# Attention heads taken in fours instead of pairs, on one core of Trainium2

## The chip, the cores and the metric

The kernel runs on one core of a Trainium2 chip. The metric is device time in microseconds (us) of one launch. Engines are named as in the profile: PE is TensorE's matmul, PEld its weight load, DVE is VectorE, ACT is ScalarE, POOL is GpSimd, SP is SyncE. PSUM has eight banks (`bank[0]` to `bank[7]`) of 128 partitions by 512 floats.

## The reference

One transformer layer with modulation: attention, then a mixture of eight experts. The input has 2 batches of 512 tokens, 256 features; attention has 16 heads of size 16. Only the attention matters here.

```python
logits = einsum('bnth,bnsh->bnts', q, k)
logits = _cross_head_proj(logits, pre_qw1, pre_qw2, pre_kw1, pre_kw2, pre_qdd, pre_kdd)
logits = where(mask, logits, finfo.min)
probs = softmax(logits, axis=-1)
probs = _cross_head_proj(probs, post_qw1, post_qw2, post_kw1, post_kw2, post_qdd, post_kdd)
o = einsum('bnts,bnsh->bnth', probs, v)

def _cross_head_proj(inputs, qw1, qw2, kw1, kw2, qdd, kdd):
    h_q = einsum('bnts,btin->btsi', inputs, qw1)
    out = inputs + einsum('btsi,btin->bnts', h_q, qw2)
    h_k = einsum('bnts,bsin->btsi', inputs, kw1)
    out = out + einsum('btsi,bsin->bnts', h_k, kw2)
    out = out + inputs * transpose(qdd)[..., None] + inputs * transpose(kdd)[..., None, :]
```

Each head's logits are a product of queries and keys, plus two mixing terms that come through all heads with weights of the query row (two of them, R = 2) and two with weights of the key row. The probabilities are mixed in the same way, so sums over heads with query weights and with key weights are needed of them.

## The kernel before

All matrices are float32. A batch is cut into TI = 4 query tiles of 128 rows. Query tile `t` sees `128(t+1)` keys (causal), key tile `s` is seen by `512-128s` queries.

Ahead of the loop over heads, `HQ` (query-side mix) and `HK` (key-side mix) of all heads are worked out. The loop then takes heads in pairs: `PAIRS` = 8 per batch, each with 4 steps, `STEPS` = 32 per batch. Step `u` is tile `t = u % 4` of pair `q = u // 4`. Each engine has its own written order over `u`, and semaphores tie them together:

- ACT `products(u)` writes `HQ[0]` times a weight into the two logits banks of the step (banks 0, 1 or 2, 3 in turn; this seed is later added to), and `HQ[1]` times a weight into an SBUF buffer `ZT`.
- PE `logits(u)` adds the scores. Queries and keys of a head fill 32 partitions, so the two heads of a pair are in two of the four 32-row groups of the array, in `QCg` and `KCg`, which SP loads by DMA for each pair (`load_rows`). Then it adds, for each key tile up to `t` and both r, `HK` times a diagonal matrix `DG` (the key-side mix, made by POOL `diagonals`), and the mask.
- DVE `logits(u)` adds `ZT`, takes the minimum of each row and writes to `XH`. ACT `exponentials(u)` makes the exponentials and their sums. DVE `sums_inverted` and POOL `sum_weights` make the reciprocals, the weights `w1r` and the scaled identity `RD_T`. DVE `query_sums` adds `XH` times `w1r` into `Hp`, twice per head.
- `T_LAG` = 5 steps later PE `transposes` turns the tiles of `XH` (a product with `RD_T`) into banks 4 and 5, ACT `transposed` copies them to `PTS`, DVE `key_sums` adds them with weights into `Hk`, twice per head. One step later PE `values` multiplies with `VK` (32 columns per head, so two of four 32-column groups) into bank 6 or 7, by turns of four heads.
- After each four heads PE `own_transposes`, with a copy by ACT (`own_copied`) ahead of it, and DVE `own_outputs` behind it, give these heads' own outputs.

After the loop of a batch, PE L1275, L1287 and on turn the sums into values (`sums_transposes`, `sums_values`). The loop runs twice, once for each batch. The experts follow.

The order on PE within a step is `logits(u)`, `transposes(u-5)`, `values(u-6)`. On ACT it is `products(u+1)`, `transposed(u-5)`, `exponentials(u)`. On DVE it is `sums_inverted(u-1)`, `logits(u)`, `key_sums(u-5)`, `query_sums(u-1)`.

## Time and profile before

| | |
|---|---|
| three runs | 683.77, 689.19, 689.08 us (median 689.08) |
| profiled execution | 682.28 us, span from first to last instruction 680.5 us |
| PE, DVE, ACT, POOL busy | 603.0, 492.1, 340.8, 178.3 us |
| mean granted TensorE clock | 0.949 of full speed |
| loop over heads, batch 0 | from 104.2 us to 288.0 us |
| loop over heads, batch 1 | begins at 354.2 us |

The profiled execution has 1.8 us outside its span. An engine's busy share of the whole span mixes stages; the loop over heads has its own shares, in the rows below.

### The profile page before, as it was taken

The numbers are of one execution on the slowest core, as the hardware profiler recorded it, in microseconds if no ns is written. First come the engines' busy times: TensorE is split into PE (matmuls) and PEld (weight loads), VectorE is DVE, ScalarE is ACT, GpSimd is POOL, SyncE is SP. The second block draws the span as 40 slices with busy tenths as digits, with TensorE's granted clock in tenths as the row PEclk, the third lists the DMA queues.
The fourth block names the chain that finished last, engine by engine and source line by source line (L and its number), as shares of the span: only waits on it lengthen the run. The fifth ranks groups of instructions, "written<-read, shape, count | busy, mean of one in ns | idle before, by whom it ended". The sixth has DMA issues, their size and how long they took to land.

```text
span 680.5 us, 11500 instructions
## 1 busy us (share of the span) xinstructions
PE 603.0 (89%) x3788; PEld 453.3 (67%) x3788; DVE 492.1 (72%) x1269; ACT 340.8 (50%) x879; POOL 178.3 (26%) x290
## 2 busy tenths in 40 slices
PE   3999999899999998786988999999997785979990
PEld 1787657787787876475857878777775464646650
DVE  5444973889999999755766799999999647634434
ACT  2445628776768665210638577667782211313320
POOL 1000443333343323101424333333332002351104
PEclk9899998899999999899899999999998997689995
DMA  8200010000000000000023020000000430022214
GB/s 293 82 2 0 1 32 1 16 17 17 16 2 18 16 2 1 0 1 0 17 68 98 7 63 16 18 16 11 7 2 0 131 104 0 8 94 63 77 47 132
DMA packets 20474, 25.45 MB, mean 37 GB/s; under 512 B 3296, under 2 KB 16352, under 8 KB 20416
## 3 DMA queue, kind: packets, MB, share of 16 engines
q1 hardware_dynamic: 18928, 20.66, 10.1%
q0 software_dynamic: 1488, 4.07, 2.0%
q8 instruction: 31, 0.51, 0.3%
q14 instruction: 27, 0.22, 0.1%
HBM read 14.49 MB, written 6.03 MB: 30 GB/s over the span
## 4 chain that ended last, share of the span: by engine, by line
PE 77%; DVE 11%; issue 3%; DMA 2%; ACT 2%; POOL 2%; SPq 1%; POOLq 0%; DVEq 0%; ACTq 0%
PE bank L1217 23%; PE bank L1229 10%; PE bank L1209 7%; PE bank L1242 5%; PE bank L1376 4%; PE bank L1287 3%; PE bank L1292 3%; PE bank L1180 3%; PE bank L1169 2%; PE bank L1101 2%; PE bank L1392 2%; PE bank L1158 2%; DVE late L912 2%; PE bank L1110 2%; DVE early L900 1%
## 5 line engine op out<-in xcount | busy, mean ns | idle before, releaser
L1217 PEld LDWEIGHTS bank<-DG,HK 128*128 128x128 f32 x1280 | 156.9, 196 | 29.5 <-issue 22.1
L1217 PE MATMUL bank<-DG,HK 128*128 128x128 f32 x1280 | 171.2, 287 | 0.0
L912 DVE SCALAR_TENSOR_TENSOR late<-bank,W,late 128x512 f32<-128x512 f32 (+3 forms) x256 | 129.0, 546 | 13.2 <-ACT PT L650 2.9
L471 POOL TENSOR_TENSOR w1r<-W,rsum 128x4 f32<-128x4 f32 x64 | 12.9, 202 | 243.9 <-DVE rsum L889 243.9
L463 POOL TENSOR_TENSOR DG<-ident,W 128x512 f32<-128x512 f32 x64 | 72.0, 1131 | 8.3 <-DVE big L823 8.3
L628 ACT ACTIVATE bank<-HQ,W 128x128 f32<-128x128 f32 (+3 forms) x128 | 61.8, 513 | 19.1 <-PE bank L1196 19.1
L650 ACT ACTIVATE PT<-bank 128x512 f32<-128x512 f32 (+1 forms) x64 | 31.4, 491 | 79.6 <-PE bank L1229 79.2
L900 DVE SCALAR_TENSOR_TENSOR early<-big,w1r,early 128x128 f32<-128x128 f32 (+3 forms) x128 | 66.0, 556 | 1.1
L1209 PE MATMUL bank<-KCg,QCg 32*128 32x128 f32 (+3 forms) x256 | 52.2, 482 | 7.9 <-ACT Y L630 3.6
L1209 PEld LDWEIGHTS bank<-KCg,QCg 32*128 32x128 f32 x256 | 19.7, 183 | 33.8 <-issue 33.6
L641 ACT ACTIVATE big<-big,rowmin 128x128 f32<-128x128 f32 (+3 forms) x64 | 35.2, 552 | 7.0 <-DVE rowmin L879 7.0
L1030 DVE SCALAR_TENSOR_TENSOR Y<-Y,bank 128x256 f32<-128x256 f32 x23 | 9.7, 421 | 38.6 <-ACT Y L702 38.6
L448 POOL COPY late<-big 128x256 f32<-128x256 f32 x8 | 4.7, 588 | 121.9 <-issue 63.4
L900 DVE SCALAR_TENSOR_TENSOR early<-X,w1r,early 128x128 f32<-128x128 f32 (+3 forms) x64 | 34.8, 584 | 0.0
L900 DVE SCALAR_TENSOR_TENSOR early<-late,w1r,early 128x128 f32<-128x128 f32 (+3 forms) x64 | 32.5, 549 | 1.1
L650 ACT ACTIVATE big<-bank 128x384 f32<-128x384 f32 (+1 forms) x64 | 22.9, 377 | 16.0 <-PE bank L1229 14.1
L707 ACT ACTIVATE hT<-bank 128x256 f32<-128x256 f32 x23 | 8.8, 384 | 41.5 <-PE bank L1383 41.5
L676 ACT ACTIVATE hT<-bank 128x256 f32<-128x256 f32 x8 | 3.1, 384 | 52.2 <-PE bank L1298 52.2
L630 ACT ACTIVATE X<-HQ,W 128x128 f32<-128x128 f32 (+1 forms) x64 | 28.6, 494 | 0.0
L941 DVE TENSOR_TENSOR ou<-bank,W 128x256 f32<-128x256 f32 x16 | 6.0, 420 | 30.8 <-PE bank L1292 30.8
L1218 PE MATMUL bank<-mask_b,ident_b 128*128 128x128 bf16 x128 | 28.3, 221 | 0.0
L1376 PE MATMUL bank<-big,O 128*128 x60 | 28.2, 593 | 0.0
(229 smaller groups left out, 1269.4 us busy)
## 6 DMA issues: line engine op xcount, KB each, us to landing
QCg<-QC SPq DMA_DIRECT2D x16, 128.0 KB, 2.2
KCg<-KC SPq DMA_DIRECT2D x16, 128.0 KB, 2.3
big<-in_gate_w SPq DMA_DIRECT2D x8, 256.0 KB, 3.7
big<-in_up_w SPq DMA_DIRECT2D x8, 256.0 KB, 3.9
big<-in_down_w SPq DMA_DIRECT2D x8, 256.0 KB, 5.0
slots_in<-late SPq DMA_DIRECT2D x1, 1920.0 KB, 11.9
DG<-slots_in POOLq DMA_DIRECT2D x15, 128.0 KB, 2.3
slots_out<-PT SPq DMA_DIRECT2D x15, 128.0 KB, 1.7
```

The costliest lines, as they stand in the source:

```text
L463: pool.tensor_tensor(DG[:, q % 2, s, :, :, :], bc(bc(ident[:, :], 1, 2), 1, R), bc(w2, 3, P), ALU.mult).then_inc(pair_ready, 1)
L628: act.activation(bank[u % 2 * 2 + j][:, 0:P * (t + 1)], HQ[:, 0, TRI[t]:TRI[t + 1]], ACT.Copy, scale=weight(b * TI + t, 0, 2, 2 * q + j))
L630: ins = act.activation(ZT[u % 2][j][:, 0:P * (t + 1)], HQ[:, 1, TRI[t]:TRI[t + 1]], ACT.Copy, scale=weight(b * TI + t, 0, 3, 2 * q + j))
L641: act.activation(x, x, ACT.Exp, bias=rowmin[:, t, j:j + 1], scale=-1.0, accum_out=rowsum[:, t, j:j + 1]).then_inc(exp_done, 1)
L650: act.activation(PTS[u % 2][j][:, 0:P * (TI - s)], bank[4 + j][:, 0:P * (TI - s)], ACT.Copy).then_inc(pt_ready, 1)
L900: ins = dve.scalar_tensor_tensor(hp, XH[q % 2][j][:, TRI[t]:TRI[t + 1]], w1r[:, t, r, j:j + 1], hp, ALU.mult, ALU.add)
L912: ins = dve.scalar_tensor_tensor(hk, bank[4 + j][:, 0:P * (TI - s)], weight(b * TI + s, 3, r, 2 * q + j), hk, ALU.mult, ALU.add)
L1209: pe.matmul(bank[u % 2 * 2 + j][:, 0:P * (t + 1)], QCg[row:row + 32, P * t:P * (t + 1)], KCg[row:row + 32, 0:P * (t + 1)], start=False, st ...
L1217: pe.matmul(bk[:, s * P:(s + 1) * P], HK[:, r, off:off + P], DG[:, p, s, r, j, :], start=False, stop=False, skip_group_check=True)
L1229: mm = pe.matmul(bank[4 + j][:, (t - s) * P:(t - s + 1) * P], XH[q % 2][j][:, TRI[t] + s * P:TRI[t] + (s + 1) * P], RD_T[q % 2][t][:, j, : ...
L1242: mm = pe.matmul(bank[6 + g % 2][col:col + 32, P * s:T], VK[:, s, 2 * q + j, :, :].rearrange("p u h -> p (u h)"), PTS[u % 2][j][:, 0:P * ( ...
L1376: mm = pe.matmul(bank[n % 2][:, :], src[:, c, :], w[:, c, :], start=(c == 0), stop=(c == KT - 1))
```

## The change

Heads are taken in fours: `G` = 4 groups per batch, `STEPS` = 16 steps per batch, each step with four heads. The number of products, additions and copies of each kind stays. What changes:

- Scores: PE `scores(u)` issues the four heads' products one behind the other, in the four row groups, into four banks, and waits until all four are seeded. The two heads' products of two steps before become four in one. `values(u)` issues four heads in four column groups, all into bank 6, and waits for all four copies. It now stands at the head of a step, ahead of `scores`.
- Five logits banks (0, 1, 2, 3, 7) in a ring by head, instead of two pairs. ACT's `seed(h)` and `term(h)` are separate and are issued 5 and 4 heads ahead. Bank 7 is so no longer there for the values, and `values` of the next four heads waits until `own_outputs` of the last has read bank 6.
- `T_LAG` becomes 4 steps of four heads, `V_LAG` 5: transpositions and key sums of a head run a whole group (16 head steps) behind its logits, where before they ran 5 steps of two heads (10 head steps) behind.
- Per head, PE alternates `transposes(u-4, j)` and `key_terms(u, j)`; DVE alternates `logits(u, j)`, `key_sums(u-4, j)`, `query_sums(u-1, j)`; ACT alternates `transposed`, `exponential`, `seed`, `term`.
- `load_rows` brings all 128 partitions once for four heads, after the first head of the step before has its logits. The diagonals of key tile 0 have two buffers (`DG0`), the others one. POOL's `value_factors` come after all steps.

In the diff, old lines are left out (they are in the listing above); in `XH`, `ZT`, `PTS`, `rowmin`, `rowsum`, `rsum`, `w1r` and `RD_T` there are now four heads' places instead of two times two.

```diff
+STEPS = G * TI
+LOGIT_BANKS = (0, 1, 2, 3, 7)
+T_LAG, V_LAG = 4, 5
 STACKS = (0, 2, 1, 4, 3)
...
+def logit_bank(h):
+    return bank[LOGIT_BANKS[h % len(LOGIT_BANKS)]]
...
+    def load_rows(b, g):
+        U = b * STEPS + g * TI
+        after(sp, logit_mm, 4 * (U - 1) + 1)
         for dst, src in ((QCg, QC), (KCg, KC)):
...
+        def diagonals(g, p, s):
+            U = b * STEPS + g * TI
+            after(pool, logit_mm, 4 * (U if s > 0 else U - TI))
+            w2 = weights_of(b * TI + s)[:, 1, 2:4, 4 * g + 2 * p:4 * g + 2 * p + 2]
+            pool.tensor_tensor(DG[:, p, s, :, :, :] if s > 0 else DG0[g % 2][:, p, :, :, :], bc(bc(ident[:, :], 1, 2), 1, R), bc(w2, 3, P), ALU.mult).then_inc(pair_ready, 1)
+        def sum_weights(u, p):
+            t, g = at(u)
             U = b * STEPS + u
+            heads, js = slice(4 * g + 2 * p, 4 * g + 2 * p + 2), slice(2 * p, 2 * p + 2)
+            pool.wait_ge(rsum_ready, 2 * U + p + 1)
+            after(pool, hp_added, 4 * (U - TI) + 2 * p + 2)
+            pool.tensor_tensor(w1r[:, t, :, js], weights_of(b * TI + t)[:, 2, 0:2, heads],
+                               bc(rsum[:, t, js], 1, R), ALU.mult).then_inc(w1r_ready, 1)
+            after(pool, pt_mm, 4 * (U - TI) + 2 * p + 2)
+            pool.tensor_tensor(RD_T[t][p], bc(ident[:, :], 1, 2), bc(rsum[:, t, js], 2, P), ALU.mult).then_inc(rd_ready, 1)
...
+                sum_weights(u - 1, 1)
+            if u < STEPS and (t < TI - 1 or g + 1 < G):
+                for p in range(2):
+                    diagonals(*((g, p, t + 1) if t < TI - 1 else (g + 1, p, 0)))
+            if u < STEPS:
+                sum_weights(u, 0)
+        for i in range(TI * R):
+            value_factors(i)
...
+        def seed(h):
+            t, g = at(h // 4)
+            after(act, logit_read, 4 * b * STEPS + h - len(LOGIT_BANKS) + 1)
+            act.activation(logit_bank(4 * b * STEPS + h)[:, 0:P * (t + 1)], HQ[:, 0, TRI[t]:TRI[t + 1]], ACT.Copy, scale=weight(b * TI + t, 0, 2, 4 * g + h % 4)).then_inc(seed_ready, 1)
+        def term(h):
+            t, g = at(h // 4)
+            after(act, logit_read, 4 * b * STEPS + h - 3)
+            act.activation(ZT[h % 4][:, 0:P * (t + 1)], HQ[:, 1, TRI[t]:TRI[t + 1]], ACT.Copy, scale=weight(b * TI + t, 0, 3, 4 * g + h % 4)).then_inc(term_ready, 1)
+        def exponential(u, j):
+            t, g = at(u)
             U = b * STEPS + u
+            after(act, rsum_ready, 2 * (U - TI) + j // 2 + 1)
+            x = XH[j][:, TRI[t]:TRI[t + 1]]
+            act.wait_ge(logit_read, 4 * U + j + 1)
+            act.activation(x, x, ACT.Exp, bias=rowmin[:, t, j:j + 1], scale=-1.0, accum_out=rowsum[:, t, j:j + 1]).then_inc(exp_done, 1)
+        def transposed(u, j):
+            s, g = at(u)
+            act.wait_ge(pt_mm, 4 * (b * STEPS + u) + j + 1)
+            act.activation(PTS[j][:, 0:P * (TI - s)], bank[4 + j % 2][:, 0:P * (TI - s)], ACT.Copy).then_inc(pt_ready, 1)
...
+        for h in range(len(LOGIT_BANKS)):
+            seed(h)
+        for h in range(4):
+            term(h)
+        for u in range(STEPS + V_LAG):
+            if u >= V_LAG and (u - V_LAG) % TI == TI - 1:
+                own_copied((u - V_LAG) // TI)
+            for j in range(4):
+                if 0 <= u - T_LAG < STEPS:
+                    transposed(u - T_LAG, j)
+                if u < STEPS:
+                    exponential(u, j)
+                    h = 4 * u + j
+                    if h + len(LOGIT_BANKS) < 4 * STEPS:
+                        seed(h + len(LOGIT_BANKS))
+                    if h + 4 < 4 * STEPS:
+                        term(h + 4)
...
+        def logits(u, j):
+            t, g = at(u)
             U = b * STEPS + u
+            h = 4 * U + j
+            dve.wait_ge(logit_mm, h + 1)
+            dve.wait_ge(term_ready, h + 1)
+            after(dve, hp_added, h - 4 * TI + 1)
+            dve.sem_inc(dve_step, 1)
+            dve.tensor_tensor_reduce(out=XH[j][:, TRI[t]:TRI[t + 1]], in0=logit_bank(h)[:, 0:P * (t + 1)], in1=ZT[j][:, 0:P * (t + 1)],
+                                     scale=1.0, scalar=3e38, op0=ALU.add, op1=ALU.min,
+                                     accum_out=rowmin[:, t, j:j + 1]).then_inc(logit_read, 1)
...
+        for u in range(STEPS + V_LAG):
+            if 1 <= u < STEPS + 1:
+                sums_inverted(u - 1, 1)
+            for j in range(4):
+                if j == 3 and u < STEPS:
+                    sums_inverted(u, 0)
+                if u < STEPS:
+                    logits(u, j)
+                if 0 <= u - T_LAG < STEPS:
+                    key_sums(u - T_LAG, j)
+                if 1 <= u < STEPS + 1:
+                    query_sums(u - 1, j)
+                if j == 2 and u >= V_LAG and (u - V_LAG) % TI == TI - 1:
+                    own_outputs((u - V_LAG) // TI)
...
+        def scores(u):
+            t, g = at(u)
+            U = b * STEPS + u
             if t == 0:
+                pe.wait_ge(d_rows, 32 * (b * G + g + 1))
+            pe.wait_ge(seed_ready, 4 * U + 4)
             pe.sem_inc(pe_step, 1)
+            for j in range(4):
+                row = 32 * j
+                pe.matmul(logit_bank(4 * U + j)[:, 0:P * (t + 1)], QCg[row:row + 32, P * t:P * (t + 1)], KCg[row:row + 32, 0:P * (t + 1)],
                           start=False, stop=False, tile_position=(row, 0), skip_group_check=True)
+        def key_terms(u, j):
+            t, g = at(u)
+            U, p = b * STEPS + u, j // 2
+            bk = logit_bank(4 * U + j)
+            pe.wait_ge(pair_ready, 2 * TI * (b * G + g) + 2 * t + p + 1)
+            for s in range(t + 1):
+                dg = DG[:, p, s, :, j % 2, :] if s > 0 else DG0[g % 2][:, p, :, j % 2, :]
+                for r in range(R):
+                    off = TRK[s] + P * (t - s)
+                    pe.matmul(bk[:, s * P:(s + 1) * P], HK[:, r, off:off + P], dg[:, r, :], start=False, stop=False, skip_group_check=True)
+            pe.matmul(bk[:, t * P:(t + 1) * P], ident_b[:, :], mask_b[:, :], start=False, stop=True, skip_group_check=True).then_inc(logit_mm, 1)
+        def transposes(u, j):
+            s, g = at(u)
+            h = 4 * (b * STEPS + u) + j
+            pe.wait_ge(rd_ready, 2 * (h // 4 - s + TI - 1) + j // 2 + 1)
+            after(pe, hk_added, h - 1)
+            for t in range(s, TI):
+                mm = pe.matmul(bank[4 + j % 2][:, (t - s) * P:(t - s + 1) * P], XH[j][:, TRI[t] + s * P:TRI[t] + (s + 1) * P],
+                               RD_T[t][j // 2][:, j % 2, :], start=True, stop=True)
+            mm.then_inc(pt_mm, 1)
+        def values(u):
+            s, g = at(u)
             U = b * STEPS + u
+            if s == 0:
+                after(pe, own_read, b * G + g)
+            pe.wait_ge(pt_ready, 4 * U + 4)
+            for j in range(4):
+                mm = pe.matmul(bank[6][32 * j:32 * j + 32, P * s:T], VK[:, s, 4 * g + j, :, :].rearrange("p u h -> p (u h)"), PTS[j][:, 0:P * (TI - s)],
+                               start=(s == 0), stop=(s == TI - 1), tile_position=(0, 32 * j), skip_group_check=True)
             mm.then_inc(pv_mm, 1)
...
+        for u in range(STEPS + V_LAG):
+            if u >= V_LAG:
+                values(u - V_LAG)
             if u < STEPS:
+                scores(u)
+            for j in range(4):
+                if 0 <= u - T_LAG < STEPS:
+                    transposes(u - T_LAG, j)
+                if u < STEPS:
+                    key_terms(u, j)
+                if j == 1 and u >= V_LAG and (u - V_LAG) % TI == TI - 1:
+                    own_transposes((u - V_LAG) // TI)
```

## Rows read from the trace of the kernel before

**Rows 1.** The page's first part: busy time, share of the span, instructions.

```profile
PE 603.0 (89%) x3788; PEld 453.3 (67%) x3788; DVE 492.1 (72%) x1269; ACT 340.8 (50%) x879; POOL 178.3 (26%) x290
```

**Rows 2.** Windows: fill, steady eight steps, drain; length, then busy us per engine.

```profile
core 0: us, PE busy (x) PEld busy (x) DVE busy (x) ACT busy (x) POOL busy (x), PEclk, DMA share, GB/s
104.20:127.00 22.80, 21.00 (x141) 17.31 (x141) 13.96 (x42) 17.80 (x45) 7.64 (x13) 0.85 0.05 13
270.00:288.00 18.00, 12.06 (x70) 7.65 (x70) 15.12 (x31) 4.38 (x10) 2.37 (x4) 0.91 0.00 0
390.83:432.99 42.16, 42.02 (x326) 32.97 (x324) 39.26 (x107) 30.61 (x82) 14.13 (x24) 1.00 0.12 33
```

**Rows 3.** Waits of DVE in the steady window: us, times, longest.

```profile
DVE late L879 <- PE bank L1218: 0.9, 1, 0.9
DVE big L879 <- PE bank L1218: 0.7, 1, 0.7
```

**Rows 4.** Timeline of PE: start us, length; starts of steps and the loop's end.

```profile
104.17 0.49 PE L1209 MATMUL bank<-KCg,QCg 32*128 32x128 f32 x4 [1.48 <-issue]
...
141.87 0.49 PE L1209 MATMUL bank<-KCg,QCg 32*128 32x128 f32 x4
...
226.30 0.49 PE L1209 MATMUL bank<-KCg,QCg 32*128 32x128 f32 x4
...
288.02 0.85 PE L1275 MATMUL bank<-ident,early 128*128 128x128 f32 x6 [1.07 <-DVE O L922]
```

**Rows 5.** Timeline of PE through three steady steps, start us and length.

```profile
197.23 1.05 PE L1242 MATMUL bank<-PT,VK 128*32 128x512 f32 x4
198.21 1.13 PE L1209 MATMUL bank<-KCg,QCg 32*128 32x512 f32 x4
199.27 2.05 PE L1217 MATMUL bank<-DG,HK 128*128 128x128 f32 x16
...
201.21 2.00 PE L1217 MATMUL bank<-DG,HK 128*128 128x128 f32 x16
...
203.11 0.44 PE L1229 MATMUL bank<-late,big 128*128 128x128 f32 x2
...
204.15 0.84 PE L1242 MATMUL bank<-big,VK 128*32 128x384 f32 x4
204.92 0.49 PE L1209 MATMUL bank<-KCg,QCg 32*128 32x128 f32 x4
205.34 0.71 PE L1217 MATMUL bank<-DG,HK 128*128 128x128 f32 x4
...
205.94 0.66 PE L1217 MATMUL bank<-DG,HK 128*128 128x128 f32 x4
...
210.47 1.11 PE L1229 MATMUL bank<-RD,X 128*128 128x128 f32 x8
211.42 0.83 PE L1229 MATMUL bank<-RD,late 128*128 128x128 f32 x6
```

**Rows 6.** Single lines: shortest/median/longest ns, first and last start, widths.

```profile
L628 ACT ACTIVATE bank<-HQ,W x128: 347/513/682, 102.8 to 506.5; 128x128 f32<-128x128 f32 x32, 128x256 f32<-128x256 f32 x32, 128x384 f32<-128x384 f32 x32, 128x512 f32<-128x512 f32 x32
L630 ACT ACTIVATE Y<-HQ,W x32: 492/602/714, 105.2 to 507.7; 128x256 f32<-128x256 f32 x16, 128x512 f32<-128x512 f32 x16
L641 ACT ACTIVATE big<-big,rowmin x64: 384/556/722, 122.7 to 517.7; 128x128 f32<-128x128 f32 x16, 128x256 f32<-128x256 f32 x16, 128x384 f32<-128x384 f32 x16, 128x512 f32<-128x512 f32 x16
L650 ACT ACTIVATE PT<-bank x64: 384/491/599, 128.1 to 531.7; 128x512 f32<-128x512 f32 x32, 128x256 f32<-128x256 f32 x32
L650 ACT ACTIVATE big<-bank x64: 254/384/495, 133.6 to 533.7; 128x384 f32<-128x384 f32 x32, 128x128 f32<-128x128 f32 x32
L912 DVE SCALAR_TENSOR_TENSOR late<-bank,W,late x256: 330/546/751, 128.7 to 534.3; 128x512 f32<-128x512 f32 x32, 128x384 f32<-128x384 f32 x32, 128x256 f32<-128x256 f32 x32, 128x128 f32<-128x128 f32 x32
L879 DVE CUSTOM_DVE_ANT_0 big<-bank,Y x16: 421/558/693, 127.3 to 515.9; 128x256 f32<-128x256 f32 x8, 128x512 f32<-128x512 f32 x8
```

**Rows 7.** Timeline of DVE, start us and length: one steady step with `t` = 0.

```profile
394.69 1.32 DVE L912 SCALAR_TENSOR_TENSOR late<-bank,W,late 128x128 f32<-128x128 f32 x4
395.92 2.95 DVE L900 SCALAR_TENSOR_TENSOR early<-big,w1r,early 128x512 f32<-128x512 f32 x4
```

More of the change, by code:

```diff
@@ L658, in _ @@
-                products(0)
-                products(1)
-                for u in range(STEPS + V_LAG + 1):
-                    t, q = at(u)
-                    if 1 <= u and u + 1 < STEPS:
-                        products(u + 1)
-                    if 0 <= u - T_LAG < STEPS:
-                        transposed(u - T_LAG)
-                    if u < STEPS:
-                        exponentials(u)
-                    if u - V_LAG >= 0 and (u - V_LAG) % (2 * TI) == 2 * TI - 1:
-                        own_copied((u - V_LAG) // (2 * TI))
+                    act.activation(OT, bank[6][:, :], ACT.Copy).then_inc(own_T, 1)
@@ new lines, in key_sums @@
+                def key_sums(u, j):
+                    s, g = at(u)
+                    h = 4 * (b * STEPS + u) + j
+                    dve.wait_ge(pt_ready, h + 1)
+                    after(dve, hk_added, h)
+                    for r in range(R):
+                        hk = Hk[:, r, TRK[s]:TRK[s + 1]]
+                        ins = dve.scalar_tensor_tensor(hk, bank[4 + j % 2][:, 0:P * (TI - s)], weight(b * TI + s, 3, r, 4 * g + j), hk, ALU.mult, ALU.add)
+                    ins.then_inc(hk_added, 1)
```

219 lines of the change are left out of this document (48 added, 171 removed).

## The prediction

> **What bounds the kernel now.** I read the page's busy shares first, then windows over the loop over heads, then DVE's waits, then the timelines of PE, ACT and DVE. Over the whole span PE is busy 89%, DVE 72%, ACT about half, POOL a quarter [rows 1]; that mixes stages. In eight steady steps (four heads, 42.16 us) PE is busy 42.02 us, so PE is never free [rows 2]. The reader should then see that this is not the whole bound: DVE is busy 39.26 us there, and all its waits for PE come to 0.9 + 0.7 = 1.6 us [rows 3]. The other 1.3 us is issue time between its instructions. So DVE needs 42.16 - 1.6 = 40.6 us for four heads, whatever PE does. A lighter PE can give back at most 1.6 us in 42, that is 4% of a stretch; the loops are 2 x 184 us. At the edges DVE has time over: in the fill it is busy 13.96 of 22.8 us, in the drain 15.12 of 18 [rows 2].
>
> The frame for the sum, per batch: the first scores at 104.17, the third pair's at 141.87, the seventh's at 226.30, so four heads take (226.30 - 141.87)/2 = 42.2 us; a step after the last would begin at 268.5; the loop ends at 288.02 [rows 4].
>
> **What PE saves.** With two row groups the scores of a pair take 1.06 us start to start at 512 columns and 0.42 at 128; values take 0.98 at 512 and 0.77 at 384 [rows 5]. Between these ends I take 0.64 and 0.85 for the scores of 256 and 384, and 0.60 and 0.40 for the values of 256 and 128. Scores sum to 2.97 and values to 2.75 us per pair. Single heads aren't shown; 8 full products of 128 columns take 1.94 us [rows 5], so 512 columns of one head would take about 0.97 and the pair at 1.06 already overlaps nearly fully. Four are not shown: between 1.06 (full overlap) and 2.12 us (two at a time). I take the first plus nothing, because two cost hardly more than one. Then PE loses 5.7 us per four heads, 42.0 to 36.3. The Trainium skill (TensorE: Matmul & The Clock Gate, Part 3) gives 3.07x as measured for four row groups of 512 columns; by it four would take an estimated 4 x 0.97 / 3.07 = 1.26 us, which adds 0.2 us at the widest step, some 2 us in both batches.
>
> **What takes PE's place.** Count each new step by engine, with DVE's pace per head from the rows: key sums and query sums 0.31 us each at 128 columns and 0.72 at 512 start to start [rows 7], 0.44 and 0.58 between; the minimum about 0.2, 0.34, 0.47, 0.63 (its duration less what overlaps the next) [rows 6]. One head then costs DVE 3.1, 2.1, 2.2 and 2.4 us at t = 0 to 3. PE needs per head a transposition of 4 to 1 tiles (0.95 us for 4, 1.04 us for two heads of 2 tiles, so 0.27 for one) and key terms: 0.60 at t = 0, 1.92 at t = 3 [rows 5], 1.0 and 1.47 between. Per step PE needs 7.0, 8.5, 9.5 and 10.3 us, DVE 13.2 (with own outputs), 8.6, 9.1 and 9.8. PE can't run a step ahead, since `scores(u)` waits for all four seeds, and the last seed has a bank only once DVE has read head 2 of the step before. So even with no latency four heads need 13.2 + 8.6 + 9.5 + 10.3 = 41.6 us. That is 0.6 below now: the gain in the steady part is gone before any wait is counted.
>
> **The new wait, worked out.** Between DVE's read of head 2 of step u-1 and its first read of step u lies one chain: ACT exponential of head 2, seed, term, then the copy of transposed head 3 (queued behind them), PE `values(u-5)` (waits for that copy), `scores(u)`, one transposition, the first key terms, DVE. Queued behind the waiting `values` on PE is all of step u; DVE waits for that. Hand-offs: 0.1 into ACT, 0.05 into PE, and from the last PE start to DVE 0.4, where the matmul's own length is 0.22 of it: an estimate from the timeline's gaps, between 0.4 and 0.7 in all. Into t = 3, from [rows 5, 6]: ACT 0.61 + 0.64 + 0.61 + 0.38; PE 0.60 + 1.06 + 0.27 + 1.90; hand-offs 0.55; sum 6.6 us. Meanwhile DVE has 0.88 + 0.87 + 0.1 + 0.47 + 0.88 + 0.87 + 0.1 = 4.2 us of work. So 2.4 us of wait.
> - Into t = 2: ACT 0.50 + 0.52 + 0.50 + 0.49, PE 0.77 + 0.85 + 0.50 + 1.47, 0.55: 6.15 against 4.0; wait 2.1.
> - Into t = 1: 0.40 + 0.43 + 0.40 + 0.60, 0.98 + 0.64 + 0.73 + 1.0, 0.55: 5.7 against 6.2, no wait. But once in four steps bank 6 has to be read by `own_outputs` first, which DVE does after the sums of head 2: 1.42 + 1.45 + 0.95, then the same PE work and hand-off, 3.35 + 0.5: 7.7 against 7.1; wait 0.6.
> - Into t = 0: 0.70 + 0.32 + 0.34 + 0.25, 0.40 + 0.42 + 0.95 + 0.60, 0.55: 4.5; the scaled identity from POOL comes later by 0.2, so 4.7 against 4.4.
> - Within the steps ACT's cycle (exponential, seed, term, copy, hand-offs) is 2.44 us per head at t = 2 and 2.22 at t = 1, against DVE's 2.2 and 2.1: 0.7 us per four heads.
>
> A step is two heads, the read of the third, and the transition: 6.5 + 7.7, 4.8 + 6.15, 5.4 + 6.6, 5.5 + 4.7 = 47.3 us per four heads (45.9 in the first such group, without own outputs). Three groups: 140.5 against 3 x 42.2 = 126.6, **+13.9 us** per batch.
>
> **Fill.** No key sums run in the first group. Five seeds and four terms come first, then each first transition is ACT's: per head exponential, seed, term at 1.2, 1.55, 1.9, 1.6 us. From first scores: first read at 1.4, step 1 at 8.4, step 2 at 15.8, step 3 at 24.8, step 4 at 33.2 us. Before, the third pair's first read came at 141.87 + 1.4 - 104.17 = 39.1. **-5.9 us.** It is borrowed: the key sums left out here stand in the drain.
>
> **Drain.** Left for DVE after the last step: key sums of 16 head steps, 4 x (1.42 + 1.15 + 0.88 + 0.62) = 16.3, query sums of t = 3, 5.8, own outputs twice, 1.7: 23.8 us, and some 4 us in which copy and transposition of two banks in turn and the last values, copy and own transposition aren't covered: 28. Before: 288.02 - (268.5 + 1.4) = 18.1. **+9.9 us.** Bounds: 24 to 30.
>
> **Free edits.** POOL does the same number of instructions; with 14 of 42 us busy [rows 2] it covers them, and its later diagonals are a step ahead. The DMAs of rows start some 8 us ahead of their use. `value_factors` at the end take 16 x 0.6 / 2 = 5 us of POOL within 28 of drain.
>
> **Sum.** Per batch 13.9 - 5.9 + 9.9 = 17.9, times two is 35.8 us. I have counted hand-offs at their likely values, and some slack between steps will hide one or two of the 0.5 us items per group, so I take 33. The profiled execution took 682.28, which gives 715; the runs shown lie 1.5 to 6.9 us above it, median 689.08, so I expect 719 (4.3% slower than that median, whose 1% bound is about what can be told from no change).
>
> **Rivals.**
> - The waits are hidden (slack on ACT and PE is larger than the chain shows): groups of 41.6 us, -1.8, with the fill and drain as worked out: +2.2 per batch, 4 us in all, 693. For it: ACT is busy only 30.61 of 42.16 us [rows 2]. Against it: the chain is in order, and only its length counts. 16%, with variants between.
> - Faster: DVE runs back to back at its own 40.6 us per four heads and the drain holds only its 24 us: 3 x (-1.6) - 5.9 + 5.9 = -5 per batch, 679. The place is the step transition; it decides from a chain under 4.2 us at t = 2 and 3. It needs PE to begin the next step's key terms before four seeds are there, and the program forbids that. 6%.
> - The clock. In the fill, with PE busy 21.0 of 22.8 us, the granted clock was 0.85; in the drain 0.91; in the steady part 1.00 [rows 2]. The new steady part has PE at 36 of 47 us with gaps of 2 us. At 0.85 the PE part of each transition (3.5 us) and of the fill grows by 0.6 us: 16 x 0.6 x 2 = 19 us more, 738. The Trainium skill (TensorE: Matmul & The Clock Gate, Part 1) says that idle stretches of PE drop the clock to half; by it the transitions would be the places. 12%.
> - The groups don't overlap four ways: 5.7 us more per four heads on the chain, 2 x 4 x 5.7 = 46 us, 765. 4%.
>
> My forecast itself has 62%. **Range** 694 to 742: the lower end takes in the hidden waits, the upper the clock; the faster case and the one without overlap stay out. Faster by over 1% 0.06, within 1% 0.11, slower by over 1% 0.83.
>
> **What would show it.** In the changed profile: four scores of 512 columns in about 1.2 us; PE busy near 36 us per four heads, with idle before `values` ended by ACT's copy; DVE waiting for key terms (the mask product) 2 us at the steps t = 2 and 3 and hardly at t = 0; four heads in 46 to 47 us; the last own outputs some 28 us after the last key terms. It is wrong if the groups take under 42 us, which would mean that the copy of head 3 doesn't gate `values`, or that DVE's sums got shorter.

## The result and the profile after

The changed kernel is slower: 726.17 us (median of 4 runs, 722.61 to 727.87) against 686.42 for the kernel before (4 runs), a ratio of 1.0579 with a 95% interval of 1.0497 to 1.0662. That is 39.7 us; the profiled executions are 725.29 and 682.28, 43.0 us apart. I had said 719, in a range of 694 to 742.

The page's first part, after, to be held against [rows 1]:

```profile
PE 571.2 (79%) x3790; PEld 443.6 (61%) x3790; DVE 488.6 (68%) x1269; ACT 341.9 (47%) x879; POOL 180.3 (25%) x290
```

PE has lost 32 us of busy time and DVE 3.5 (with the same 1269 instructions); ACT and POOL have 1 and 2 us more. The reader should see that PE does less, everyone else nearly the same, and all of it takes longer: the time has gone into waiting.

Where in the loop? The starts of steps on PE (start us, length) for batch 0, to be held against [rows 4]:

```profile
105.78 0.50 PE L1219 MATMUL bank<-KCg,QCg 32*128 32x128 f32 x8 [1.44 <-issue]
...
138.16 0.50 PE L1219 MATMUL bank<-KCg,QCg 32*128 32x128 f32 x8 [0.23 <-issue]
...
182.85 0.50 PE L1219 MATMUL bank<-KCg,QCg 32*128 32x128 f32 x8
...
229.98 0.50 PE L1219 MATMUL bank<-KCg,QCg 32*128 32x128 f32 x8
...
264.94 1.14 PE L1219 MATMUL bank<-KCg,QCg 32*128 32x512 f32 x8
...
308.16 1.51 PE L1290 MATMUL bank<-ident,early 128*128 128x128 f32 x6 [1.07 <-DVE O L929]
```

The last step of each full group takes 10.75 us, so a step behind the last one would begin at 275.7. With the same cuts in both kernels, in us:

| batch 0 | before | after | difference | predicted |
|---|---|---|---|---|
| fill (first four heads) | 37.7 | 32.4 | -5.3 | -5.9 |
| three further groups | 126.6 | 137.5 | +10.9 | +13.9 |
| drain, to the loop's end | 19.6 | 32.5 | +12.9 | +9.9 |
| whole loop | 183.9 | 202.4 | +18.5 | +17.9 |

Batch 1 runs from 376.63 to 577.55 (200.9) where it ran from 354.20 to 536.89 (182.7): +18.2, made of -6.7 in the fill, +12.2 in the groups and +12.7 in the drain. The loops make 36.7 of the 43.0 us. The other 6.3 lie outside: 1.6 before the first loop, where the instructions are the same, 2.3 between the loops and 2.4 behind them.

The fill and drain windows of [rows 2] are shorter than the table's cuts, and its third line is the steady one. The fill before, with the table's cut:

```profile
104.17:141.87 37.70, 35.89 (x252) 29.04 (x253) 25.54 (x73) 26.83 (x68) 12.80 (x21) 0.91 0.03 8
```

Windows of the fill, the first full group, the second, the third and the drain, after (as [rows 2]; PEclk is the granted clock):

```profile
105.78:138.16 32.38, 26.39 (x209) 23.28 (x209) 17.44 (x60) 25.13 (x66) 10.59 (x18) 0.89 0.04 17
138.16:182.85 44.69, 36.09 (x321) 30.20 (x321) 38.48 (x103) 30.42 (x81) 14.52 (x26) 1.00 0.04 13
182.85:229.98 47.13, 38.11 (x328) 32.03 (x324) 38.55 (x107) 30.67 (x81) 14.12 (x25) 0.96 0.03 12
229.98:275.70 45.72, 36.59 (x328) 30.62 (x324) 38.93 (x107) 28.64 (x74) 12.14 (x23) 1.00 0.01 1
275.70:308.20 32.50, 19.45 (x121) 13.80 (x122) 25.63 (x51) 8.88 (x20) 7.61 (x11) 0.81 0.00 1
```

PE is busy 36.09 us in the first four heads, as reckoned (36.3), and DVE's 38.5 fill only part of 44.7. The second and third group hold the same instructions, and yet the second is 1.4 us longer, at a granted clock of 0.96 instead of 1.00; why comes below. DVE works 17.4 of the 32.4 us of the fill, and is busy 25.6 of the 32.5 us of the drain, where it waits 5.9 us: 4.2 for ACT's copies of transposed heads and 1.7 for the own outputs.

Now the wait. The timeline of the changed kernel from the read of head 2 (t = 2) to the first read of the step t = 3:

```profile
168.62 0.55 DVE L888 CUSTOM_DVE_ANT_0 big<-bank,X 128x384 f32<-128x384 f32 x1
...
169.27 0.62 ACT L648 ACTIVATE big<-big,rowmin 128x384 f32<-128x384 f32 x1 [0.18 <-DVE rowmin L888]
...
169.89 0.67 ACT L633 ACTIVATE bank<-HQ,W 128x512 f32<-128x512 f32 x1
...
170.50 0.71 ACT L639 ACTIVATE X<-HQ,W 128x512 f32<-128x512 f32 x1
...
171.11 0.36 ACT L654 ACTIVATE big<-bank 128x256 f32<-128x256 f32 x1
...
171.53 0.41 PE L1254 MATMUL bank<-PT,VK 128*32 128x256 f32 x2 [1.39 <-ACT big L654]
...
172.09 1.14 PE L1219 MATMUL bank<-KCg,QCg 32*128 32x512 f32 x8
...
173.17 0.49 PE L1242 MATMUL bank<-late,X 128*128 128x128 f32 x2
...
173.49 0.61 PE L1232 MATMUL bank<-big,HK 128*128 128x128 f32 x4
```

Read it as a relay: DVE ends at 169.17; ACT's exponential, seed (L633), term (L639) and copy (L654) follow in order; PE's values (L1254) begin when the copy ends; scores, one transposition and the key terms come behind. DVE's next read begins at 175.71 (the third row of the next fence): 6.54 us, where I had worked out 6.6. The four scores of 512 columns take 1.08 us start to start; two took 1.06 [rows 5], so four row groups cost what two did.

DVE's own timeline, its instructions that had to wait for PE (start, length, in brackets the idle time before):

```profile
140.86 0.29 DVE L888 CUSTOM_DVE_ANT_0 X<-bank,hT 128x128 f32<-128x128 f32 x1 [0.88 <-PE bank L1233]
...
164.14 0.56 DVE L888 CUSTOM_DVE_ANT_0 X<-bank,hT 128x384 f32<-128x384 f32 x1 [2.18 <-PE bank L1233]
...
175.71 0.69 DVE L888 CUSTOM_DVE_ANT_0 X<-bank,hT 128x512 f32<-128x512 f32 x1 [2.47 <-PE bank L1233]
185.21 0.29 DVE L888 CUSTOM_DVE_ANT_0 X<-bank,hT 128x128 f32<-128x128 f32 x1 [0.53 <-PE bank L1233]
200.63 0.42 DVE L888 CUSTOM_DVE_ANT_0 X<-bank,hT 128x256 f32<-128x256 f32 x1 [2.40 <-PE bank L1233]
```

Behind the fill it is nearly always head 0 of a step (`X<-bank,hT`): 2.18 into t = 2, 2.47 into t = 3, little into t = 0, and 2.40 into t = 1 in the second group, where own outputs stand ahead (none in the first group, which has none). In the kernel before these were 1.6 us in 42 [rows 3].

That last one is longer than I worked out (0.6). The timeline of PE ahead of it:

```profile
195.29 0.62 PE L1254 MATMUL bank<-PT,VK 128*32 128x512 f32 x2 [3.24 <-DVE O L929]
...
196.28 0.89 PE L1219 MATMUL bank<-KCg,QCg 32*128 32x256 f32 x8
197.11 0.80 PE L1242 MATMUL bank<-RD,X 128*128 128x128 f32 x2
...
198.55 1.80 PE L1232 MATMUL bank<-DG,HK 128*128 128x128 f32 x8
```

PE sat idle 3.24 us for `own_outputs`. The values took 0.99 us, as they do at the full clock, and then PE ran at half rate: the four key-term products of head 0 take 1.64 us up to the mask product behind them (198.55 to 200.19), where those of the next head take 0.89:

```profile
200.97 1.06 PE L1232 MATMUL bank<-DG,HK 128*128 128x128 f32 x8
201.86 0.22 PE L1233 MATMUL bank<-mask_b,ident_b 128*128 128x128 bf16 x1
```

But PE idles 3.24 us at this place in the third group too, and there no half rate follows. The same holds in batch 1: half rate in the second group, none in the third. The starts of the values, then the windows from there to DVE's read of head 0:

```profile
195.29 0.62 PE L1254 MATMUL bank<-PT,VK 128*32 128x512 f32 x2 [3.24 <-DVE O L929]
242.43 0.62 PE L1254 MATMUL bank<-PT,VK 128*32 128x512 f32 x2 [3.24 <-DVE O L929]
463.65 1.07 PE L1254 MATMUL bank<-PT,VK 128*32 128x512 f32 x2 [3.24 <-DVE O L929]
512.04 0.62 PE L1254 MATMUL bank<-PT,VK 128*32 128x512 f32 x2 [3.25 <-DVE O L929]
```

```profile
195.29:200.63 5.34, 5.34 (x34) 0.68 0.01 3
242.43:246.18 3.75, 3.75 (x34) 1.00 0.00 0
463.65:470.24 6.59, 6.59 (x34) 0.54 0.00 0
512.04:515.78 3.74, 3.74 (x34) 1.00 0.00 0
```

The same 34 instructions take 3.75 us at the full clock, against the 3.9 I had counted, and 5.34 and 6.59 where the clock fell. DVE's wait into t = 1 follows: 2.40 and 3.65 us in the second groups, 0.81 in both third ones, against the 0.6 that I worked out.

```profile
246.18 0.42 DVE L888 CUSTOM_DVE_ANT_0 X<-bank,hT 128x256 f32<-128x256 f32 x1 [0.81 <-PE bank L1233]
```

### The profile page after: what moved, and what is told of

The parts are those of the page before. It is cut to its first block, busy times and chain, and to the rows that moved or that the text cites. A ratio compares the mean times of both kernels' runs of the same rounds, so it can differ in the third digit from the quotient of the medians.

```text
span 723.6 us, 11503 instructions
## 1 busy us (share of the span) xinstructions
PE 571.2 (79%) x3790; PEld 443.6 (61%) x3790; DVE 488.6 (68%) x1269; ACT 341.9 (47%) x879; POOL 180.3 (25%) x290
## 4 chain that ended last, share of the span: by engine, by line
issue 34%; PE 31%; POOL 16%; DVE 11%; ACT 4%; DMA 2%; SPq 1%; POOLq 0%; DVEq 0%; ACTq 0%
POOL DG L466 7%; PE bank L1391 4%; PE bank L1302 3%; PE bank L1307 3%; PE bank L1111 2%; POOL RD L478 2%; DVE late L919 2%; PE bank L1407 2%; PE bank L1168 2%; PE bank L1120 2%; PE bank L1242 2%; POOL w1r L475 2%; DVE early L908 1%; PE bank L1179 1%; PE bank L1190 1%
## 5 line engine op out<-in xcount | busy, mean ns | idle before, releaser
L1232 PE MATMUL bank<-DG,HK 128*128 128x128 f32 x1024 | 136.1, 282 | 0.0
L1232 PEld LDWEIGHTS bank<-DG,HK 128*128 128x128 f32 x1024 | 127.2, 197 | 4.2 <-issue 3.6
L633 ACT ACTIVATE bank<-HQ,W 128x128 f32<-128x128 f32 (+3 forms) x128 | 65.0, 512 | 19.5 <-PE bank L1206 19.5
L1254 PE MATMUL bank<-PT,VK 128*32 128x512 f32 (+3 forms) x128 | 26.0, 487 | 42.6 <-ACT big L654 23.1
L648 ACT ACTIVATE big<-big,rowmin 128x128 f32<-128x128 f32 (+3 forms) x64 | 35.8, 559 | 31.1 <-DVE rowmin L888 31.1
L654 ACT ACTIVATE PT<-bank 128x512 f32<-128x512 f32 (+3 forms) x64 | 27.3, 426 | 35.0 <-PE bank L1242 34.2
L648 ACT ACTIVATE X<-X,rowmin 128x128 f32<-128x128 f32 (+3 forms) x32 | 18.0, 562 | 46.8 <-DVE rowmin L888 46.7
L1219 PE MATMUL bank<-KCg,QCg 32*128 32x128 f32 (+3 forms) x256 | 27.5, 499 | 15.4 <-ACT bank L633 12.0
L1232 PE MATMUL bank<-big,HK 128*128 128x128 f32 x256 | 39.0, 275 | 0.0
L1242 PE MATMUL bank<-RD,big 128*128 128x128 f32 x96 | 19.3, 313 | 23.9 <-DVE late L919 23.9
L654 ACT ACTIVATE big<-bank 128x512 f32<-128x512 f32 (+3 forms) x64 | 26.9, 420 | 20.6 <-PE bank L1242 20.6
L1040 DVE SCALAR_TENSOR_TENSOR Y<-Y,bank 128x256 f32<-128x256 f32 x23 | 9.7, 420 | 39.1 <-ACT Y L711 39.1
L1254 PEld LDWEIGHTS bank<-PT,VK 128*32 128x32 f32 x128 | 4.8, 111 | 49.7 <-ACT big L654 26.9
L1232 PEld LDWEIGHTS bank<-big,HK 128*128 128x128 f32 x256 | 33.7, 192 | 0.0
L908 DVE SCALAR_TENSOR_TENSOR early<-late,w1r,early 128x128 f32<-128x128 f32 (+3 forms) x64 | 33.2, 559 | 0.0
## 6 DMA issues: line engine op xcount, KB each, us to landing
slots_in<-late SPq DMA_DIRECT2D x1, 1920.0 KB, 11.7
```

Source lines behind the costliest of these rows:

```text
L633: act.activation(logit_bank(4 * b * STEPS + h)[:, 0:P * (t + 1)], HQ[:, 0, TRI[t]:TRI[t + 1]], ACT.Copy, scale=weight(b * TI + t, 0, 2, 4 ...
L648: act.activation(x, x, ACT.Exp, bias=rowmin[:, t, j:j + 1], scale=-1.0, accum_out=rowsum[:, t, j:j + 1]).then_inc(exp_done, 1)
L654: act.activation(PTS[j][:, 0:P * (TI - s)], bank[4 + j % 2][:, 0:P * (TI - s)], ACT.Copy).then_inc(pt_ready, 1)
L908: ins = dve.scalar_tensor_tensor(hp, XH[j][:, TRI[t]:TRI[t + 1]], w1r[:, t, r, j:j + 1], hp, ALU.mult, ALU.add)
L1219: pe.matmul(logit_bank(4 * U + j)[:, 0:P * (t + 1)], QCg[row:row + 32, P * t:P * (t + 1)], KCg[row:row + 32, 0:P * (t + 1)], start=False, ...
L1232: pe.matmul(bk[:, s * P:(s + 1) * P], HK[:, r, off:off + P], dg[:, r, :], start=False, stop=False, skip_group_check=True)
```

## The experiments

All are timed beside the kernel before on the same chip; the ratio is to it, with its 95% interval. The changed kernel itself is at 1.0579. "Group" is four heads start to start on PE in batch 0, first the group without own outputs, then one with them; fill, drain and loop as in the table above.

**1. The copy of a transposed head one place earlier in ACT's order.**

```diff
+                    if 0 <= u - T_LAG < STEPS:
+                        transposed(u - T_LAG, 0)
                     for j in range(4):
-                        if 0 <= u - T_LAG < STEPS:
-                            transposed(u - T_LAG, j)
+                        if j < 3 and 0 <= u - T_LAG < STEPS:
+                            transposed(u - T_LAG, j + 1)
                         if u < STEPS:
                             exponential(u, j)
```

> The changed kernel, with ACT's copy of a transposed head put one place earlier in its order (ahead of the exponentials of the head before). Chain theory (the copy of head 3 gates the values, and these the next scores): the copy, a term and most of the values leave the chain from the read of head 2 to the next step's first read. Into t = 2 it falls from 6.15 to 4.7 us, into t = 3 from 6.6 to 5.4 us, the other two stay (DVE's own work and the scaled identity are later there): 2.6 us less for four heads, a group of 44.7 us becomes 42.1, and the kernel some 16 us faster than the changed one, 710 us. Rival (the waits come from PE's key terms or the two transposition banks, whatever the values do): within 2 us of the changed kernel.

Measured 705.63 us (expected 710), ratio 1.0273 [1.0215, 1.033]: half of the loss is gone, by one change of place of an instruction. Groups 41.2 (from 44.7; expected 42.1) and 44.1 us. DVE's waits into t = 2 and 3 fall from 2.18 and 2.47 to 1.40 and 1.46 us. The chain theory holds, the rival falls. The windows of both groups:

```profile
137.79:179.02 41.23, 36.10 (x321) 30.22 (x321) 37.49 (x101) 30.42 (x81) 14.19 (x24) 1.00 0.04 14
179.02:223.16 44.14, 37.94 (x329) 31.39 (x325) 38.22 (x107) 30.71 (x82) 14.13 (x24) 0.96 0.04 13
```

PE does the same work as in the changed kernel (36.1 us). It is the order that cost 3.5 us in the first group; in the second it is 3.0 and in the third 1.4 (44.3 from 45.7), where the granted clock is 0.96 and had been 1.00. Fill 32.4, drain 33.2: the edit doesn't shorten these.

**2. Scores ahead of values on PE.**

```diff
-                    if u >= V_LAG:
-                        values(u - V_LAG)
                     if u < STEPS:
                         scores(u)
+                    if u >= V_LAG:
+                        values(u - V_LAG)
```

> The changed kernel, with the scores of a step issued ahead of the values on PE. Chain theory: the scores run while PE would wait for the copy of head 3, so they leave the chain: 0.85 us into t = 2, 1.0 into t = 3, 0.6 into t = 1 where the own outputs are waited for, nothing into t = 0; 2.3 us for four heads, about 14 us in all, 712 us. Rival (the seeds are the last to come, not the copy): no change.

Measured 714.53 us (expected 712), ratio 1.0408 [1.0343, 1.0472]; first group 42.2 us, 2.5 less than the changed kernel's. As expected: the scores leave the chain, the copy stays in it. Together with 1 this says which link was late: the copy, not the seed.

**3. The kernel before with half of the key terms.** This leaves out one of the two key-side mixing products per tile.

```diff
-                            for r in range(R):
+                            for r in range(1):
                                 off = TRK[s] + P * (t - s)
```

> The kernel before, with only one of the two key-side products per tile (half of the key-side mix of the logits is left out), which takes 9.4 us of PE's work out of each four heads (42.0 to 32.6). If DVE is right behind PE as I read it, four heads go only from 42.2 to 40.6 to 41 us, and with a shorter fill the kernel gains 10 to 18 us. If PE alone bounds the steady part and DVE has real room, four heads fall toward 36 us and the kernel gains some 45 us.

Measured 667.08 us, ratio 0.9714 [0.9646, 0.9783]. Its steady window:

```profile
179.75:220.10 40.35, 35.30 (x247) 24.35 (x245) 38.84 (x107) 30.27 (x81) 14.14 (x25) 1.00 0.06 14
```

Four heads go from 42.2 to 40.35 us, not toward 36; the other groups take between 39.3 and 40.1. So a PE relieved of more than the change relieves it of gives back 1.8 to 2.9 us in 42: DVE stands right behind. Its own need is somewhat under the 40.6 us that I had read from its waits. The gain of 20 us is a bit more than expected. In batch 0 the groups give 6.6 us and the fill 3.7, while the drain is 1.4 longer. (PE is busy 35.3 us here, where 9.4 less than 42.0 would be 32.6; the cause is open, and it doesn't bear on the length of the group.)

**4. Four logits banks instead of five.**

```diff
-        LOGIT_BANKS = (0, 1, 2, 3, 7)
+        LOGIT_BANKS = (0, 1, 2, 3)
```

> The changed kernel with four logits banks instead of five in the ring (bank 7 is left idle). The last seed of a step then waits for the read of head 3 instead of head 2. Chain theory: from the read of head 3 to the next first read the chain is 4.4 us into t = 2 and 5.0 into t = 3 against 1.9 us of DVE work, 3.6 into t = 0 against 1.9, 3.8 into t = 1 against 3.0; some 3.4 us more wait for four heads than with five banks, 20 to 26 us in all, about 750 us. Rival (the fifth bank buys nothing, since the copy of head 3 is later than the seed): within 3 us of the changed kernel.

Measured 769.93 us, ratio 1.1177 [1.1087, 1.1266]: 44 us worse than the changed kernel, where I expected 20 to 26. The expectation counted groups alone, and these fit in sum: 26 us in both batches. But they don't fit one by one: the first group of batch 1, at a clock of 1.00, is 47.1 us (from 44.6), the one of batch 0, at 0.93, is 50.2 (from 44.7), and the second one 50.6 (from 47.1). The other 18 us are in the fills, 41.1 and 39.1 us where they were 32.4 and 30.0, and I had left these out. The mean granted clock of the kernel is 0.894 against 0.931. The fifth bank is worth 44 us to this kernel; what taking bank 7 from the values costs was not run by itself.

**5. Copy and own outputs each one head earlier.** This is experiment 1 with two more edits:

```diff
-                        if j == 1 and u >= V_LAG and (u - V_LAG) % TI == TI - 1:
+                        if j == 0 and u >= V_LAG and (u - V_LAG) % TI == TI - 1:
                             own_transposes((u - V_LAG) // TI)
-                        if j == 2 and u >= V_LAG and (u - V_LAG) % TI == TI - 1:
+                        if j == 1 and u >= V_LAG and (u - V_LAG) % TI == TI - 1:
                             own_outputs((u - V_LAG) // TI)
```

> The kernel copy_ahead, with PE's own transpositions and DVE's own outputs each one head earlier in their step. In copy_ahead PE sits idle 3.2 us ahead of the values that need bank 6 back, once in each four heads and once in the drain, and the matmuls behind run at half rate for some us. Chain theory (bank 6, which the five-bank ring took from the alternation, gates these values through DVE's order): a head of DVE's work (3.1 us) goes out of that wait, six times in the kernel, 12 to 20 us in all, 686 to 694 us. Rival (DVE's own work was the bound there, and the wait only shows it): within 3 us of copy_ahead.

Measured 705.06 us, ratio 1.0292 [1.0254, 1.0331]: no gain on experiment 1 that these intervals can show. My expectation was wrong and the rival right. PE's starts of three steps (first experiment 1, then this one), both in batch 1:

```profile
440.29 0.50 PE L1221 MATMUL bank<-KCg,QCg 32*128 32x128 f32 x8
...
454.50 0.71 PE L1221 MATMUL bank<-KCg,QCg 32*128 32x256 f32 x8
...
463.81 0.93 PE L1221 MATMUL bank<-KCg,QCg 32*128 32x384 f32 x8
```

```profile
437.75 0.50 PE L1221 MATMUL bank<-KCg,QCg 32*128 32x128 f32 x8
...
449.36 0.71 PE L1221 MATMUL bank<-KCg,QCg 32*128 32x256 f32 x8 [0.18 <-ACT bank L633]
...
461.05 0.93 PE L1221 MATMUL bank<-KCg,QCg 32*128 32x384 f32 x8
```

The step with the wait falls from 14.2 to 11.6 us, and the next grows from 9.3 to 11.7: the two take 23.5 and 23.3 us. Here the granted clock was 1.00 in both. PE's 3.2 us of idle time ahead of the values were real, but with the copy repaired DVE had as much work in that stretch (22.0 and 22.6 us busy), so the wait moved. In the other three groups with own outputs the idle time had been followed by a lower clock (0.96 in the group), and without it they are 1.1 to 1.3 us shorter: 43.0, 43.0 and 42.8 us instead of 44.1, 44.3 and 44.1. The drain of batch 1 gives 2.2 us of that back. The two drains of this kernel hold the same instructions and differ, as far as the profile shows, only in the granted clock:

```profile
265.83:298.17 32.34, 20.29 (x125) 14.24 (x121) 26.25 (x53) 8.90 (x20) 7.95 (x12) 0.81 0.00 1
523.35:558.61 35.26, 24.68 (x125) 17.08 (x121) 26.23 (x53) 8.89 (x20) 7.95 (x12) 0.61 0.00 1
```

**6. Experiment 5, and scores two heads at a time.**

```diff
-                    pe.wait_ge(seed_ready, 4 * U + 4)
+                    pe.wait_ge(seed_ready, 4 * U + 2 * p + 2)
                     pe.sem_inc(pe_step, 1)
-                    for j in range(4):
+                    for j in range(2 * p, 2 * p + 2):
```

with `scores(u, j // 2)` ahead of heads 0 and 2, and the wait of `load_rows` two heads later.

> The kernel copy_own, with the scores issued two heads at a time, ahead of heads 0 and 2 of a step (as the pairs of the kernel before), each waiting for its own two seeds. PE's work for four heads rises by some 3 us to 39 us, still under DVE's 40.6 us. If the wait for all four seeds still costs DVE time, four heads come to 41 us and the kernel gains 3 to 8 us on copy_own. Rival (with copy and own outputs ahead, DVE is the bound already): no gain, or up to 6 us slower through the doubled scores.

Measured 708.86 us, ratio 1.0354 [1.0309, 1.0398]: 3.8 us slower than experiment 5. The wait for four seeds isn't what holds the groups of the repaired kernel: they get longer, 43.1 and 44.7 us from 41.2 and 43.0, with PE busy 39.1 and 39.7 us. In the fill it does hold: that falls from 32.4 to 29.0 us. The sum is a loss.

**7. The kernel before, two steps more of lag.**

```diff
-        T_LAG, K_LAG, V_LAG, O_LAG = 5, 5, 6, 7
+        T_LAG, K_LAG, V_LAG, O_LAG = 7, 7, 8, 9
```

> The kernel before, with transpositions and key sums 7 steps of two heads behind the logits instead of 5, values 8, own outputs 9. Moves 4 head steps of key sums (4.1 us of DVE per batch) from the fill to the drain, as the change moves 6 and a half. By my account of fill and drain the fill gets shorter by PE's share of it (3.3 us) and the drain longer by DVE's (4.1 us or somewhat more): 1 to 2 us per batch, 2 to 4 us in all, slower. Rival (the lag is what costs, whole): 8 us or more slower.

Measured 705.49 us, ratio 1.0313 [1.0269, 1.0357]: 21 us slower, not 2 to 4. Per batch the fill is 33.4 us (-4.3), the 24 steps behind it 131.8 (+5.3; each step now pairs other tile sizes, which I take for the cause without having tested it), the drain 28.8 (+9.2). The drains, before and with more lag:

```profile
268.40:288.00 19.60, 12.92 (x74) 8.20 (x73) 16.61 (x34) 5.74 (x15) 2.37 (x4) 0.91 0.00 1
```

```profile
271.00:299.90 28.90, 19.86 (x109) 12.27 (x105) 22.25 (x45) 8.65 (x21) 1.92 (x4) 0.88 0.00 1
```

Of the 9.2 us, DVE's busy time is 5.6. Its waits for ACT's copies rise from 0.9 to 5.3 us: this is the ring of transposition, copy and key sum, which go through banks 4 and 5 in turn. A head step put off costs the drain more than its sums. Fill and drain together are +4.9 us per batch; the rest of the loss is in the steps between.

**8. The changed kernel with half of the key sums of the last group.** Leaves out one of the two key-weighted sums for these heads.

```diff
-                    for r in range(R):
+                    for r in range(R if u < STEPS - TI else 1):
                         hk = Hk[:, r, TRK[s]:TRK[s + 1]]
```

> The changed kernel, with only one of the two key sums for each head of the last group of a batch (the other is left out), 8.1 us of DVE's work per batch, all of it in the drain. If DVE's deferred work sets the drain's length as I reckoned (24 of 28 us), the drain gets 5 to 7 us shorter per batch, 10 to 14 us in all. Rival (the ring of copy, transposition and values sets it): under 3 us per batch.

Measured 719.67 us, ratio 1.0508 [1.0469, 1.0546]: by the ratios some 5 us less than the changed kernel, with intervals that overlap. The profile is plainer: the drains are 28.3 and 29.4 us in the two batches against 32.5 and 32.3. That is 4.1 and 2.9 us less, under the 5 to 7 that I expected and about at the rival's 3. DVE's busy time in the first drain falls from 25.6 to 19.0 us, while its waits rise from 5.9 to 8.5. So DVE's deferred work and the ring lie near each other: take some of one away and the other holds.

**9. Experiment 1, and four banks for the last group's transpositions.**

```diff
+        def turn_bank(u, j):
+            return bank[(4, 5, 0, 1)[j] if u >= STEPS - TI else 4 + j % 2]
...
-                    after(pe, hk_added, h - 1)
+                    if u >= STEPS - TI and j >= 2:
+                        pe.wait_ge(logit_read, 4 * (b + 1) * STEPS)
+                    after(pe, hk_added, h - 3 if u > STEPS - TI or (u == STEPS - TI and j >= 2) else h - 1)
```

> The kernel copy_ahead, with four PSUM banks instead of two for the transposed heads of a batch's last group (the logits banks 0 and 1 are free by then). If the ring of transposition, copy and key sum in two banks costs the drain what DVE waits there (4.2 us), it gets 2 to 3 us shorter per batch, 4 to 6 us in all; the rest of the 32 us is DVE's put-off work and stays. Rival (the ring is covered by DVE's work): under 1.5 us in all.

Measured 699.75 us, ratio 1.0225 [1.0175, 1.0275]: by the ratios 3 us less than experiment 1, with intervals that overlap. In the profile the drains are 29.5 and 30.0 us in the two batches against 33.2 and 33.0: 3.7 and 3.0 us, a little over the 2 to 3 that I expected. This is the ring's part.

**10. Experiment 1, and DVE makes the terms in the fill.**

```diff
+                def term(h):
+                    t, g = at(h // 4)
+                    after(dve, logit_read, 4 * b * STEPS + h - 3)
+                    made[h] = done.mark(dve.tensor_scalar(ZT[h % 4][:, 0:P * (t + 1)], HQ[:, 1, TRI[t]:TRI[t + 1]], weight(b * TI + t, 0, 3, 4 * g + h % 4), None, ALU.mult))
```

for `h` below 16, two heads ahead; ACT makes the others.

> The kernel copy_ahead, with the query-side terms of a batch's first four steps made by DVE instead of ACT. In the first group the changed kernel has ACT busy 25 of 32 us and DVE 17. If ACT's exponential, seed and term set the pace of the fill there, it falls from 32.4 to 26 to 28 us and the kernel gains 8 to 13 us on copy_ahead. Rival (PE's key terms or the transition set it): under 3 us.

Measured 707.98 us, ratio 1.0328 [1.0279, 1.0377]: no gain. The four steps of the fill took 6.2, 8.7, 8.4 and 9.1 us in experiment 1 and 4.3, 6.7, 8.7 and 11.1 here: the first two are faster, as ACT's pace would have it, the last gives it back. A window around the start of that last step:

```profile
125.70:131.00 5.30, 5.30 (x31) 3.92 (x32) 2.08 (x7) 0.97 (x3) 3.41 (x6) 0.68 0.00 0
```

PE is busy all through, at a granted clock of 0.68; in experiment 1 that step had 1.00. In the end the fill is 30.8 against 32.4 us in batch 0, and 30.9 against 30.0 in batch 1. ACT sets the pace in the narrow steps; in the widest PE does, at whatever clock it is granted. The expectation counted only the first.

**11. All repairs of the fours together** (1, 5, 9, 10).

> Heads in fours with all repairs at once: copy a head ahead, own outputs a head ahead, DVE's terms in the first group, four banks in the drain. If the parts add up: 705 less 10 less 5, about 690 us, at best level with the kernel before, since the drain still holds a group's key sums. Rival (a repaired wait turns up elsewhere): 697 us or more.

Measured 693.79 us, ratio 1.0116 [1.0067, 1.0165]. Batch 0: fill 30.8, groups 126.8 for three, drain 28.8, loop 186.4, against 183.9 for the kernel before. The groups are back at the old pace (126.6), and no better; the drain still holds 9 us more than before, the fill gives back 7. The expectation of about 690 us was a little low, and the result lies between it and the rival's 697.

**12. The kernel before, with only the values in fours.** Even pairs' transposed tiles (s above 0) wait in a buffer of their own, and four heads are multiplied in one go; orders and lags stay.

```diff
+                    if p == 0 and s > 0:
+                        return
                     pe.wait_ge(pt_ready, 2 * U + 2)
+                    for v in ((u,) if s == 0 else (u - TI, u)):
+                        for j in range(2):
+                            n = 2 * at(v)[1] + j
+                            col = 32 * (n % 4)
```

> The kernel before, pairs, lags and orders kept, but for the values of key tiles 1 to 3: the transposed even pair waits in its own buffer, and four heads are multiplied at once in four column groups when the odd pair is there. Takes 0.77 + 0.60 + 0.40 = 1.8 us of PE's work out of four heads (42.0 to 40.2 us) and no engine's sums are put off. If DVE's 40.6 us is the next bound, four heads come to 40.6 to 41.2 us and the kernel gains 6 to 10 us, about 677 us. Rival (the savings of PE are lost in waits in any order, since the orders are too tight): within 2 us of the kernel before.

Measured 688.01 us over 12 runs, ratio 1.006 [1.0029, 1.009]: no gain, slower by half a percent. Its window of four heads:

```profile
183.30:225.20 41.90, 40.73 (x325) 32.72 (x325) 39.20 (x108) 30.65 (x82) 14.15 (x24) 1.00 0.06 14
```

PE's busy time fell by 1.3 us, the group by 0.3, and the gain of 6 to 10 us that I expected did not come. DVE still waits 1.7 us for PE's logits. As I read it, the values are now bunched in every second pair, and the wide steps, where DVE waits, have as much PE work ahead of them as before; no run tests this. The loop of batch 0 takes 183.8 us, as before. In the profile the loop of batch 1 is 2.3 us longer and the part behind it 2.6; why stays open.

## Why the prediction was right, and where it missed

- **The bound.** That DVE stood 1.6 us behind PE in 42 was the step on which all else rests. Experiment 3 shows it by itself: 39.3 to 40.35 us with PE relieved, 40.6 predicted.
- **Row and column groups.** Four scores at 512 columns take 1.08 us, two took 1.06. PE's work fell to 36.1 us per group (36.3 predicted). The change does what it says. The Trainium skill's figure for four row groups (TensorE: Matmul & The Clock Gate, Part 3) would have made an estimated 1.26 us; the trace shows 1.08.
- **The new chain.** 6.54 us into t = 3 (6.6), with DVE waiting 2.47 us (2.4) and 2.18 into t = 2 (2.1). Experiments 1 and 2 show that its links are the ones named.
- **The groups.** 44.7, 47.1 and 45.7 us in batch 0 (45.9, 47.3 and 47.3). That the second fits so well is luck: from DVE's read of head 0 to the next its steps took 15.4, 10.7, 11.6 and 9.5 us, where I had 14.2, 10.95, 12.0 and 10.2. Its wait for own outputs was 1.8 us longer than sized, and its other three steps 1.4 us shorter in sum. The third group says what the wait is without the fall of the clock: 0.81 us, near the 0.6, and the group 1.6 us under the forecast.
- **The fill.** -5.3 us in batch 0, -6.7 in batch 1 (-5.9).
- **The drain: the term of the sum that was mis-sized.** I had +9.9 and a length of 28 (24 to 30), counted from a first read 1.4 us behind the table's cut; by that count it is 31.1 us, outside my bounds, and +12.9 in the table. I took DVE's work, 23.8 us, and added 4 us for what isn't covered. DVE was busy 25.6 us and waited 5.9. Experiments 7, 8 and 9 show that the ring of two banks and DVE's work are of nearly equal length, so that neither alone sets it, and the granted clock there is 0.81. (The 1.4 us were off too: DVE's read stands 2.4 us behind the scores in the changed kernel, 185.21 against 182.85; counted from there the drain is 30.1 us.)
- **The loop's sum** was 17.9 us per batch, and 18.5 and 18.2 came. That it fits so closely is luck: the groups were 3.0 and 1.7 us less than forecast, the drain 3.0 and 2.8 more.
- **The shading.** The sum was 35.8 us and the loops took 36.7. I lowered it to 33 on the ground that some slack would hide parts of it. Nothing hid them. (The range's lower end of 694 us, meant to take in the hidden waits, leaves out their own 693 by 1 us.)
- **Outside the loop.** 6.3 us that I had not counted. Between the loops the granted clock is 0.92 (308.2 to 376.6 us) against 0.95 in the kernel before (288.0 to 354.2), and the first transpositions there take 1.51 instead of 0.85 us. So part of this is likely a clock that fell in the drain. The 1.6 us ahead of the first loop have no cause in the code: with the same instructions ahead, the first scores start at 104.4 us in experiment 2 and at 107.3 in experiment 8, so a difference of this size says nothing.
- **The clock rival** (738 us) did not come as a whole, since the first group ran at 1.00, but in pieces: 0.96 and 0.93 in the second group of the two batches, 0.81 in the drains. The rule of the Trainium skill that I set beside it (Part 1 of the same page: idle stretches of PE lower the clock) agrees with two of the four stretches shown in the section on the result, where half rate follows 3.24 us of idle time. In the other two the same idle time was followed by the full clock.
